# Graph attention on 8 cores: a fifth block of the attention product in 16-bit halves, and q's stationary layout by DMA

**Trace summary.** How to read it: one execution, slowest core, us unless ns; L and a number is a source line. 1 busy time by engine, 2 the same in 40 slices (tenths; PEclk the granted TensorE clock), 3 DMA queues, 4 the chain that set the end, 5 groups by cost and what they waited for, 6 DMA issues and landing times.

```text
span 380.4 us, 8954 instructions; the slowest of 8 cores (377.1 to 380.4 us)
## 1 busy us (share of the span) xinstructions
PE 359.4 (94%) x3519; PEld 296.8 (78%) x3519; DVE 327.1 (86%) x696; ACT 310.4 (82%) x548; POOL 281.4 (74%) x251
## 2 busy tenths in 40 slices
PE   6578789999999999999999999999999999999995
PEld 2247657788888888887888888887888888888894
DVE  3798779999999999999999999999999998997711
ACT  1584877989898999999998999989998999969623
POOL 1653098999799797979788797979788797764911
PEclk9688899999999999999999999999999999999999
DMA  4321001020210303030200303030100101010111
GB/s 125 130 65 48 0 6 52 2 81 33 68 45 3 112 2 111 2 112 3 78 35 2 113 2 110 3 112 2 56 2 5 54 1 57 3 58 2 55 57 57
DMA packets 5370, 17.68 MB, mean 46 GB/s; under 512 B 592, under 2 KB 1104, under 8 KB 5328
## 3 DMA queue, kind: packets, MB, share of 16 engines
q1 hardware_dynamic: 5184, 16.91, 12.5%
q10 hardware_dynamic: 144, 0.20, 0.2%
HBM read 8.72 MB, written 8.39 MB: 45 GB/s over the span
## 4 chain that ended last, share of the span: by engine, by line
PE 84%; POOL 5%; ACT 3%; DVE 3%; DMA 3%; issue 1%; SPq 0%; POOLq 0%
PE zpsums L353 31%; PE energy L321 13%; PE zpsums L349 7%; PE zpsums L351 7%; PE zpsums L350 7%; PE bank_a L411 4%; PE bank_a L403 2%; PE bank_a L405 2%; PE bank_a L404 2%; PE bank_b L394 2%; PE bank_b L393 2%; PE bank_b L395 2%; DMA more_sb<-in_more 2%; POOL prob_pair L1023 2%; DVE energy L563 2%; DMA x_sb<-in_x 1%
## 5 line engine op out<-in xcount | busy, mean ns | idle before, releaser
L563 DVE TENSOR_SCALAR_CACHE_REDUCE energy<-energy,nbeta 128x1024 f32<-128x1024 f32 x126 | 161.9, 1287 | 12.8 <-PE energy L321 12.6
L353 PE MATMUL zpsums<-ut,prob 128*128 128x129 f32 x1016 | 141.8, 282 | 0.3 <-POOL ut L1013 0.3
L353 PEld LDWEIGHTS zpsums<-ut,prob 128*128 128x128 f32 x1016 | 124.7, 193 | 0.6 <-POOL ut L1013 0.4
L1023 POOL TENSOR_TENSOR prob_pair<-wide,prob_pair 128x1024 bf16<-128x1024 f32 x45 | 95.4, 2134 | 0.0
L351 PE MATMUL zpsums<-ut_hi,prob_pair 128*128 128x129 f16 x476 | 87.8, 220 | 0.0
L349 PE MATMUL zpsums<-ut_hi,prob_pair 128*128 128x129 f16 x476 | 87.7, 222 | 0.1
L350 PE MATMUL zpsums<-ut_lo,prob_pair 128*128 128x129 bf16 x476 | 87.7, 219 | 0.0
L820 ACT ACTIVATE wide<-energy,nbias_up 128x1024 f32<-128x1024 f32 x60 | 66.6, 1110 | 19.6 <-DVE nbias_up L568 19.6
L820 ACT ACTIVATE prob<-energy,nbias 128x1024 f32<-128x1024 f32 x63 | 70.4, 1117 | 11.2 <-DVE energy L563 11.2
L321 PE MATMUL energy<-q_mov,q_sta 128*128 128x512 f16 x252 | 76.4, 387 | 2.8 <-ACT wide L820 1.5
L1013 POOL TENSOR_TENSOR ut<-u_raw,ut 128x512 f32<-128x512 f32 (+1 forms) x33 | 38.7, 1173 | 32.6 <-DVE ut L594 30.4
(11 more groups left out here) (159 smaller groups left out, 596.4 us busy)
## 6 DMA issues: line engine op xcount, KB each, us to landing
x_sb<-in_x SPq DMA_DIRECT2D x15, 512.0 KB, 3.9
out_y<-xhy SPq DMA_DIRECT2D x15, 512.0 KB, 2.9
x_sb<-in_x SPq DMA_DIRECT2D x2, 256.0 KB, 5.1
out_y<-xhy SPq DMA_DIRECT2D x1, 256.0 KB, 2.6
out_y<-xhy SPq DMA_DIRECT2D x2, 128.0 KB, 1.9
first_sb<-in_first ACTq DMA_DIRECT2D x1, 192.0 KB, 5.1
more_sb<-in_more SPq DMA_DIRECT2D x1, 131.5 KB, 6.2
```

What stands on the lines that cost most here:

```text
L353: mm = pe.matmul(z, prob_f32(b, n)[:, cols], ut[:, b % 2, n, :], start=(n == 0), stop=(n == T - 1))
L563: lowest = dve.tensor_scalar(e_block(b, k)[:, :], e_block(b, k)[:, :], nbeta[:, :], None, ALU.mult, ALU.min, accum_out=nbias[:, k:k + 1])
L1023: pool.tensor_tensor(prob_lo(b, n), wide[:, n, :], prob_hi(b, n), ALU.subtract).then_inc(pool_lo_done, 1)
```

**Starting point.**

| | before |
|---|---|
| time, median of 3 runs (us) | 381.06 (380.61 to 381.35) |
| profiled execution, its own time (us) | 382.25 |
| its span on the slowest core (us) | 380.4 |
| PE busy (share of the span) | 359.4 us (94%) |
| DVE busy | 327.1 us (86%) |
| ACT busy | 310.4 us (82%) |
| POOL busy | 281.4 us (74%) |
| chain of waits by engine | PE 84%, POOL 5%, ACT 3%, DVE 3%, DMA 3% |

**Task.**

```python
h = relu(layernorm(x, axis=-1))
q = einsum('dc,bcn->bnd', wq, h)                 # 32 x 1024 for each batch
energy = q @ q.T                                 # 1024 x 1024
attn = softmax(energy, axis=-1)
attn = attn / (1e-9 + attn.sum(axis=1, keepdims=True))
v = adj @ h + bv
r = v @ attn                                     # 128 x 1024
t = batchnorm(adj @ (h - r) + bt)                # per channel: mean, var, gamma, beta
out = x + h + relu(t)
```

**Change tried.** Block 4 is split like blocks 0 to 3, with its rounding on ScalarE and its subtraction on GpSimd; `attend` takes it last, after blocks 5 to 7. The 16-bit copies of ut are made in two parts, for blocks 0 to 3 and for block 4. ScalarE writes the rounded q straight into q_sta, and two SBUF-to-SBUF DMAs for each half copy the remaining parts from q_mov into groups 1 and 3 of q_sta, where VectorE computed them before. Layer norm has three GpSimd instructions in place of four. The order of the work in the loop is changed on every engine. The hunks left out are the buffers' sizes, semaphores and the same edits in the part ahead of the loop.

```diff
...
             return 0 <= b < B
         def split(b, n):
-            return b > 0 and n < HB
+            return b > 0 and n < SPLIT
+
+        def split_half(g):
+            return slice(g * HB, SPLIT if g else HB)
+
+
+
+        def attend_order(b):
+            return [*range(HB), *range(SPLIT, T), *range(HB, SPLIT)] if b else list(range(T))
         def soft_eps(b):
             return SOFT_EPS * 2.0 ** SHIFT if b else SOFT_EPS
         def prob_f32(b, n):
-            if n >= HB:
-                return prob[:, b % 2, n - HB, :]
+            if n >= SPLIT:
+                return prob[:, b % 2, n - SPLIT, :]
             return wide[:, n, :] if b else prob_pair[:, 0, n, :, :].rearrange("p a n -> p (a n)").bitcast(F32)
         def prob_hi(b, n):
...
         def hi_written(b, n):
             if n == 2:
                 return pool_hi_done, b
-            return act_hi_done, 3 * (b - 1) + (1, 2, None, 3)[n]
+            return act_hi_done, 4 * (b - 1) + (1, 2, None, 3, 4)[n]
         def lo_written(b, n):
-            return (pool_lo_done, 3 * (b - 1) + n) if n else (dve_lo_done, b)
+            return (pool_lo_done, 4 * (b - 1) + n) if n else (dve_lo_done, b)
         def halves(g):
             return slice(g * HALF, (g + 1) * HALF)
...
                 if b == 1:
                     sp.dma_start(more_sb[:, :], more_weights).then_inc(more_in, 16)
+            def move_q(b):
+                for g in range(2):
+                    sp.wait_ge(split_done, 2 * b + g + 1)
+                    for group, rest in ((1, 2), (3, 3)):
+                        sp.dma_start(q_sta[group * D:(group + 1) * D, b % 2, halves(g)],
+                                     q_mov[rest * D:(rest + 1) * D, b % 2, halves(g)]).then_inc(q_moved[g], 16)
+
             for c in range(B + 1):
                 if has(c) and has(c + SLOTS):
                     sp.wait_ge(xh_done, c + 1)
                     sp.dma_start(x_sb[:, c % SLOTS, :], x[c + SLOTS]).then_inc(x_in[c % SLOTS], 16)
+                if has(c + 1):
+                    move_q(c + 1)
                 if has(c - 2):
                     sp.wait_ge(y_done, 2 * (c - 2) + 2)
...
         def _(pe):
             def energies(b, k):
+                if b and k % HB == 0:
+                    pe.wait_ge(q_moved[k // HB], 32 * b)
                 if b and k == 0:
                     pe.wait_ge(split_done, 2 * b + 2)
                 elif k == 0:
...
                 elif m == 0:
                     pe.wait_ge(prob_done, T - 2)
-                z = z_block(b, m)
-                for n in blocks:
+                z, order = z_block(b, m), attend_order(b)
+                first, last = order[0], order[-1]
+                for n in blocks or order:
                     if (b, m, n) == (0, 0, HB):
                         pe.wait_ge(first_ut_done, 1)
                     elif (b, m, n) == (0, 0, HB + HB // 2):
                         pe.wait_ge(ut_done, 2)
-                    elif m == 0 and n % HB == 0:
-                        pe.wait_ge(ut_done, 2 * b + n // HB + 1)
+                    elif m == 0 and (n == 0 or n == SPLIT and b):
+                        pe.wait_ge(ut_done, 2 * b + (1 if n == 0 else 2))
                     cols = slice(m * P, (m + 1) * P)
                     if split(b, n):
-                        if (m, n) == (0, 0):
-                            pe.wait_ge(ut_hi_done, b)
-                            pe.wait_ge(ut_lo_done, b)
+                        if m == 0 and n % HB == 0:
+                            pe.wait_ge(ut_hi_done, 2 * (b - 1) + n // HB + 1)
+                            pe.wait_ge(ut_lo_done, 2 * (b - 1) + n // HB + 1)
                         if m == 0:
                             pe.wait_ge(*lo_written(b, n))
                         hi, lo = prob_hi(b, n)[:, cols], prob_lo(b, n)[:, cols]
-                        pe.matmul(z, hi, ut_hi[:, b % 2, n, :], start=(n == 0), stop=False)
+                        pe.matmul(z, hi, ut_hi[:, b % 2, n, :], start=(n == first), stop=False)
                         pe.matmul(z, hi, ut_lo[:, b % 2, n, :], start=False, stop=False)
-                        pe.matmul(z, lo, ut_hi[:, b % 2, n, :], start=False, stop=False)
+                        mm = pe.matmul(z, lo, ut_hi[:, b % 2, n, :], start=False, stop=(n == last))
                     else:
                         mm = pe.matmul(z, prob_f32(b, n)[:, cols], ut[:, b % 2, n, :],
-                                       start=(n == 0), stop=(n == T - 1))
-                if T - 1 in blocks:
+                                       start=(n == first), stop=(n == last))
+                if blocks is None or last in blocks:
                     mm.then_inc(z_done, 1)
             def project_q(b, g):
...
             for c in range(2, B):
                 energies(c, 0)
+                energies(c, 1)
                 attend(c - 2, T - 1)
-                energies(c, 1)
                 attend(c - 1, 0)
-                attend(c - 1, 1)
-                energies(c, 2)
                 if has(c + 1):
                     project_q(c + 1, 0)
+                energies(c, 2)
+                attend(c - 1, 1)
                 energies(c, 3)
                 transform(c - 2, 1)
+                project_u(c, 0)
+                energies(c, 4)
                 attend(c - 1, 2)
-                energies(c, 4)
+                energies(c, 5)
                 attend(c - 1, 3)
-                project_u(c, 0)
-                energies(c, 5)
                 if has(c + 1):
                     project_q(c + 1, 1)
                 attend(c - 1, 4)
                 energies(c, 6)
+                project_u(c, 1)
+                energies(c, 7)
                 attend(c - 1, 5)
-                energies(c, 7)
                 transform(c - 1, 0)
-                project_u(c, 1)
                 attend(c - 1, 6)
...
             def invert_rowsum(b, g):
                 blocks = slice(g * HB, (g + 1) * HB)
                 dve.wait_ge(prob_done, T * b + (g + 1) * HB)
-                sums = rowsum[:, b % 2, blocks]
                 if b and g:
-                    dve.tensor_scalar(rowsum_down[:, :], sums, 2.0 ** -SHIFT, None, ALU.mult).then_inc(down_done, 1)
+                    plain = rowsum[:, b % 2, SPLIT:T]
+                    dve.tensor_scalar(plain, plain, 2.0 ** -SHIFT, None, ALU.mult).then_inc(down_done, 1)
                     dve.wait_ge(down_done, b)
-                    sums = rowsum_down[:, :]
-                dve.reciprocal(ut[:, b % 2, blocks, P:W], sums.rearrange("p (t a) -> p t a", a=1)
+                dve.reciprocal(ut[:, b % 2, blocks, P:W], rowsum[:, b % 2, blocks].rearrange("p (t a) -> p t a", a=1)
                                ).then_inc(inv_done, 1)
             def add_c(b, g):
...
                 dve.wait_ge(*hi_written(b, n))
                 dve.tensor_tensor(prob_lo(b, n), wide[:, n, :], prob_hi(b, n), ALU.subtract).then_inc(dve_lo_done, 1)
-            def low_ut(b):
-                dve.wait_ge(ut_hi_done, b)
-                dve.scalar_tensor_tensor(ut_lo[:, b % 2, :, :], ut[:, b % 2, 0:HB, :], 2.0 ** SHIFT,
-                                         ut_hi[:, b % 2, :, :], ALU.mult, ALU.subtract).then_inc(ut_lo_done, 1)
+            def low_ut(b, g):
+                blocks = split_half(g)
+                dve.wait_ge(ut_hi_done, 2 * (b - 1) + g + 1)
+                dve.scalar_tensor_tensor(ut_lo[:, b % 2, blocks, :], ut[:, b % 2, blocks, :], 2.0 ** SHIFT,
+                                         ut_hi[:, b % 2, blocks, :], ALU.mult, ALU.subtract).then_inc(ut_lo_done, 1)
             def limit_u():
                 dve.wait_ge(limit_ready, 1)
...
                 bank, half = bank_a if g else bank_b, halves(g)
+                high = q_sta[:, b % 2, half]
                 dve.wait_ge(qhi_done, 2 * b + g + 1)
                 if mov:
-                    ins = dve.scalar_tensor_tensor(q_mov[:, b % 2, half], q_hi[:, half], mask_mov, bank[:, :],
-                                                   ALU.mult, ALU.add)
-                    if b == 0 and not sta:
+                    ins = dve.scalar_tensor_tensor(q_mov[:, b % 2, half], high, mask_mov, bank[:, :], ALU.mult, ALU.add)
+                    if b:
+                        ins.then_inc(split_done, 1)
+                    elif g == 1:
                         ins.then_inc(mov_done, 1)
-                if sta:
-                    dve.scalar_tensor_tensor(q_sta[:, b % 2, half], q_hi[:, half], mask_sta, bank[:, :],
-                                             ALU.mult, ALU.add).then_inc(split_done, 1)
+                if sta and b == 0:
+                    dve.scalar_tensor_tensor(high, high, mask_sta, bank[:, :], ALU.mult, ALU.add).then_inc(split_done, 1)
             dve.memset(idle_work[:, :], 0.0).then_inc(idle_ready, 1)
...
             for c in range(2, B):
                 invert_rowsum(c - 1, 1)
-                low_ut(c - 1)
+                low_ut(c - 1, 0)
```

(89 more changed lines are left out.)

**Outcome.** Run time went up by 3.8%.

The kernel takes 395.73 us (median of 4 runs, 395.07 to 396.24) where the kernel before took 381.21 in the runs beside it: a ratio of 1.0379 (95% interval 1.0356 to 1.0403), 14.5 us slower. Now and then a run of some kernel comes out several per cent longer, with a lower granted clock on one die; the times here are medians without such runs.

A forecast was written before the change was run, and what follows sets the result against it. TensorE was taken to set the steady time: 0.52 us saved a batch, about 7.7 us over 15 batches, of which 5.5 us stay after waits of 0.15 us a batch. The forecast was 375.5 us, between 372.5 and 380.5.

The forecast's parts named there:

- the sum of VectorE's work: VectorE, per batch: 20.05 us of work, less two q_sta operations of 0.74 us, plus small ones, about 19 us.
- all engines fit under a batch of 20.82 us: Steady batch: ScalarE 20.5 us, GpSimd about 19.8, VectorE about 19, all under 20.82, ScalarE by only 0.3 us.
- waits: Steady batch: some of ScalarE's waits reach TensorE, about 0.15 us a batch, so 5.5 of 7.7 us stay.
- The saving on TensorE: Splitting a fifth block saves 0.065 us in each of 8 row groups, 0.52 us a batch, about 7.7 us.
- The forecast batch: Steady batch on TensorE without gaps: 20.82 us where it was 21.34, with waits of about 0.15 us expected.
- the stated way to a slower kernel: ScalarE sets the batch, keeping half its waiting: 21.55 us a batch, about 384 us; chance of slower 0.13.

**Why the prediction was wrong.**

- The forecast was 375.5 us, faster; the kernel took 395.73, slower by 3.8%. **The main cause is that VectorE's operations at the turn of a batch are held up while GpSimd runs an instruction.** In the changed kernel scaling 128x3 row sums took 1.14 us instead of 0.16, the first ut_lo part 1.64 instead of 0.67, and the second, of 128x129, 0.47 instead of 0.28. TensorE waits for the last of them for 1.01 us a batch. With these three written so that each reads one input, in the form that also writes a minimum (which leaves out the subtraction of ut_hi), and with everything else kept, they took 0.16, 0.66 and 0.28 us, the batch fell from 22.08 to 20.97 us and the kernel to 383.0 us.
- The Trainium skill has the rule in "SBUF — State Buffer", section "Who interferes with whom": VectorE and GpSimd share a pair of ports; a VectorE instruction with two SBUF inputs contends with a GpSimd instruction that reads SBUF, a `tensor_scalar` can contend when it runs in a two-port mode, and `tensor_scalar` in the form that writes out its accumulator is not among those that can enter one. The traces agree: 1.14 us for the row sums in the plain form and 0.16 in the accumulating one, over a GpSimd that was busy for 95% and 97% of the stretch. In which mode the plain form ran no trace shows.
- The step that failed is the sum of VectorE's work, and with it the statement that all engines fit under a batch of 20.82 us. The prediction took two q_sta operations of 0.74 us off 20.05 us, added small ones and came to about 19 us; it was 21.2. The three held-up operations account for the difference with 0.99 + 0.97 + 0.19 = 2.15 us, and in the kernel with the one-input operations it was 19.1. The prediction added durations that had been measured while GpSimd stood idle at that place. Before the change GpSimd had waited 2.1 us a batch there for VectorE; the fifth subtraction, of 2.1 us, took that gap away. For waits the prediction had 0.15 us a batch; TensorE waited 1.01. Busy time was treated as a property of the instruction, and it depended on the neighbour. The trace of the kernel before already has this, in VectorE's own subtraction of two SBUF inputs (timelines of VectorE and GpSimd):

```profile
43.06 1.22 DVE L610 TENSOR_TENSOR prob_pair<-wide,prob_pair 128x1024 bf16<-128x1024 f32 x1
...
207.61 2.01 DVE L610 TENSOR_TENSOR prob_pair<-wide,prob_pair 128x1024 bf16<-128x1024 f32 x1
...
48.06 2.27 POOL L994 TENSOR_TENSOR hid_lo<-hid,hid_hi 128x512 f16<-128x512 f32 x2 [9.65 <-ACT hid_hi L826]
...
207.26 1.28 POOL L1030 TENSOR_TENSOR xhy<-xhy,act_t 128x512 f32<-128x512 f32 x1
```

The first of the two ran while GpSimd was idle, for the 9.65 us ahead of 48.06. The second started 0.93 us before the end of GpSimd's instruction, at 208.54, and took 0.79 us longer.

- The saving on TensorE was right in kind and too large: 0.52 us a batch forecast, 21.34 - 20.97 = 0.37 measured once the pause was gone. The forecast batch, 20.82 us and 0.15 of waits, is the same 20.97, but by luck: TensorE idled for 0.03 us a batch there. Why the saving is smaller stays open. ScalarE, named as the tightest engine, came to 20.6 us, 20.5 forecast, and was not the limit; the stated way to a slower kernel, ScalarE setting the batch, did not happen.
- That the spare time decides is too simple as well. With the fifth subtraction cut to 64 columns GpSimd waited 1.6 us there again and the first ut_lo part took its 0.67 us, but the kernel still took 391.9 us: the ut_lo part of block 4, new and standing behind two row minima, ran into the next GpSimd instruction and took 1.12 us. With that part moved one row minimum earlier, VectorE was busy for 97% of the stretch, the chain of waits ran over VectorE and ScalarE, and the kernel took 400.1 us. Without the fifth block the rest of the change took 382.8 us.
- The prediction did not look at the first turn of the loop. There the added subtraction stood ahead of a layer norm on GpSimd: ScalarE waited 3.9 us, TensorE paused three times, its granted clock was 0.54 for 6 us, and 4.15 us were lost by batch 2. Two of the pauses ended with a held-up ut_lo part, of 2.48 and 1.15 us. The order is the larger share: the turn, 27.0 us, was 26.1 with the one-input operations and 23.1 with the layer norm and the second ut part ahead of that subtraction. With this order the kernel took 393.2 us; with both edits together 380.3 us, 0.3% under the kernel before, without the subtraction of ut_hi.

**What to carry to other kernels.**

Before work is added to GpSimd, list the VectorE operations that run beside it and read two SBUF inputs or rescale a few SBUF columns (three here; a scaling of one column took 0.15 us every time). Price each with up to what is left of the running GpSimd instruction on top, where it stands in a loop that other engines wait for. Look at what an idle gap on one engine was giving its neighbour before filling it. And look at the first turn of a pipelined loop by itself: an item that fits in the steady list can stand ahead of the one that starts the pipeline.

**What the runs showed of the hardware.**

The hold-up does not go by the size of the operation but by what was left of GpSimd's instruction: three columns lost as much as 516 did, 0.99 and 0.97 us. Not every VectorE operation in SBUF is held up: reciprocals of 128x4, between the two, took 0.17 to 0.18 us in every kernel, and the scaling of one column (128x1, nbias_up) 0.15 us in all 75 cases of the changed kernel. GpSimd loses too: its scaling of ut took 1.50 us beside a held-up ut_lo and 1.04 alone, and its subtractions 2.38 us in the mean where they took 2.13 before; of the four in a batch, the one that began under VectorE's own subtraction took 3.11 us. The four SBUF transfers of q's parts a batch, 32 KB each, landed 1.8 us after issue in the median, and no wait of TensorE for them is listed.
